# Score products over a head's 32 rows, key and query products in alternating row groups, in a fused two-layer kernel

**Profile.** One profiled execution on the slowest core, in us unless ns is written; L12 is line 12 of the kernel. 1 busy time (PEld: TensorE's weight loads), 2 busy tenths in 40 slices (PEclk: granted clock), 3 DMA queues, 4 the chain that ended last, 5 costly groups with the idle time before them and its releaser, 6 DMA issues.

```text
span 402.7 us, 7402 instructions
## 1 busy us (share of the span) xinstructions
PE 305.1 (76%) x2316; PEld 248.6 (62%) x2317; DVE 263.0 (65%) x874; ACT 202.9 (50%) x411; POOL 156.9 (39%) x279
## 2 busy tenths in 40 slices
PE   1469786271466899999999999987498999999900
PEld 0458774110332678777878787764388899999800
DVE  4647887398994988979789797957366232222216
ACT  1136664364923567566665666555153434534404
POOL 4350111360453401214362726336435645445520
PEclk9869998577558889999999999999599999999965
DMA  7435573555010011001121101001726687877145
GB/s 190 163 130 206 230 272 46 66 83 117 5 39 2 15 34 33 21 21 33 40 57 28 49 20 48 2 29 50 273 59 215 220 250 214 233 245 232 46 160 172
DMA packets 30618, 43.76 MB, mean 109 GB/s; under 512 B 5075, under 2 KB 24086, under 8 KB 30198
## 3 DMA queue, kind: packets, MB, share of 16 engines
q1 hardware_dynamic: 25798, 35.71, 30.7%
q0 software_dynamic: 3008, 6.23, 4.9%
q10 hardware_dynamic: 1776, 1.38, 1.1%
HBM read 21.99 MB, written 15.01 MB: 92 GB/s over the span
## 4 chain that ended last, share of the span: by engine, by line
PE 40%; issue 18%; POOL 17%; DVE 11%; DMA 9%; ACT 2%; POOLq 0%; DVEq 0%; SPq 0%
PE bank L1424 35%; POOL y_rows L655 10%; DMA k_all<-k_hi 4%; POOL sorted_rows L604 2%; DVE nmax L1166 2%; POOL k_all L315 2%; DMA y_in<-y_rows 2%; DMA xg<-sorted_rows 1%; DVE xn L913 1%; DMA sorted_rows<-token_row,place 1%; PE bank L1672 1%; PE bank L1450 1%; POOL x L545 1%; DMA x<-in_x 1%; PE bank L1684 1%
## 5 line engine op out<-in xcount | busy, mean ns | idle before, releaser
L818 ACT ACTIVATE probs<-bank 128x512 f32<-128x512 f32 x128 | 71.0, 597 | 44.0 <-PE bank L1424 43.8
L1166 DVE TENSOR_REDUCE nmax<-bank 128x2 f32<-128x512 f32 x128 | 81.8, 679 | 4.9 <-PE bank L1424 4.2
L829 ACT ACTIVATE hid<-bank,wbuf 128x256 f32<-128x256 f32 x92 | 39.6, 475 | 52.8 <-PE bank L1424 52.8
L655 POOL DMA_INDIRECT y_rows<-yout,to_row x46 | 44.1, 958 | 39.2 <-DVE yout L1373 31.3
L1424 PE MATMUL bank<-q_st,k_quad 128*128 128x256 f32 x256 | 55.9, 308 | 0.8 <-ACT probs L818 0.7
L1424 PE MATMUL bank<-k_quad,q_st 128*128 128x256 f32 x256 | 53.6, 295 | 2.0 <-DVE nmax L1166 0.8
L1424 PE MATMUL bank<-xg_t,wbuf 128*128 128x256 f32 x184 | 45.3, 391 | 2.4 <-issue 1.8
L1424 PEld LDWEIGHTS bank<-q_st,k_quad 128*128 128x128 f32 x256 | 38.6, 192 | 11.9 <-ACT probs L818 11.2
L1424 PE MATMUL bank<-wbuf,hid 128*128 128x128 f32 x368 | 45.1, 276 | 0.6 <-DVE yout L1373 0.5
L1424 PEld LDWEIGHTS bank<-wbuf,hid 128*128 128x128 f32 x368 | 43.0, 192 | 1.1 <-DVE yout L1373 1.0
L1424 PEld LDWEIGHTS bank<-k_quad,q_st 128*128 128x128 f32 x256 | 40.5, 197 | 4.4 <-DVE nmax L1166 2.6
(11 more groups left out here) (237 smaller groups left out, 581.4 us busy)
## 6 DMA issues: line engine op xcount, KB each, us to landing
wbuf<-in_moe_pack SPq DMA_DIRECT2D x23, 578.0 KB, 4.0
sorted_rows<-zeros SPq DMA_DIRECT2D x15, 572.0 KB, 4.1
k_quad<-k_all SPq DMA_DIRECT2D x64, 48.0 KB
xg<-sorted_rows SPq DMA_DIRECT2D x23, 132.0 KB, 3.4
ctx_in<-in_ctx SPq DMA_DIRECT2D x8, 128.0 KB, 2.8
x<-in_x SPq DMA_DIRECT2D x4, 256.0 KB, 5.0
k_all<-k_hi SPq DMA_DIRECT2D x16, 64.0 KB
k_all<-k_lo SPq DMA_DIRECT2D x16, 64.0 KB
```

Of the source, the lines that this page charges most:

```text
L655: pool.indirect_dma_start(out=y_rows[:, :], out_offset=bass.IndirectOffsetOnAxis(ap=to_row[n % 4][:, i:i + 1], axis=0), in_=yout[n % 3][:, ...
L818: act.activation(probs[quad % 2][:, j, :, :], bank[2 + j % 2][:, :] .rearrange("p (r s) -> p r s", r=2), ACT.Exp, scale=SC1)\
L829: act.activation(hid[n % 2][:, ch, :], bank[ch][:, 0:SLOT], ACT.Gelu, bias=wbuf[n % WB][:, B1P + ch:B1P + ch + 1]).then_inc(sem("gelued"), 1)
L1166: dve.tensor_reduce(nmax[m.par][:, gp, qt, :, j], bank[QUERY_BANKS[u % 3]][:, :].rearrange("p (r s) -> p r s", r=2), AX.X, ALU.max, negate ...
```

**Old kernel.**

- time, median of three (each): 405.3 us (403.82, 410.04, 405.3)
- span of the profiled execution, which is all that is recorded of its time: 402.7 us
- TensorE busy: 305.1 us (76%)
- VectorE busy: 263.0 us (65%)
- ScalarE busy: 202.9 us (50%)
- GpSimd busy: 156.9 us (39%)
- products by query, first to last start: 130.3 to 261.6 us
- products by key, first to last start: 141.0 to 276.0 us
- granted TensorE clock, 150 to 270 us: 1.00

**Reference program.**

```python
def _L1_xattn_ref(Q, K, V, Wq, bq, Wk, bk, Wv, bv, We, be):
    q = (Q @ Wq + bq).reshape(B, L, H, E)      # H = 16 heads, E = 8
    k = (K @ Wk + bk).reshape(B, S, H, E)
    v = (V @ Wv + bv).reshape(B, S, H, E)
    scale = 1.0 / np.sqrt(E)
    scores = jnp.einsum('blhe,bshe->bhls', q, k)
    A = jax.nn.softmax(scale * scores, axis=-1)
    out = jnp.einsum('bhls,bshd->blhd', A, v).reshape(B, L, H * E)
    return out @ We + be
...
x = x + jnp.tanh(g_xattn[1]) * _L1_xattn_ref(_layernorm(x, axis=-1), ctx_1024, ctx_1024, ...)
```

**Change tried.** The score products contract over the 32 partitions of one head alone. `k_quad`, the constant `in_quad`, the copies that set it and the DMAs that fill it are gone; the products read the keys in `k_all`, whose four groups GpSimd first sets to 1.0. Within a slot the products are issued as key, query, key, query; the two kinds belong to neighbouring slots, and so to different groups of 32 partitions. Waits for the rows of `k_all` move to GpSimd and TensorE.

```diff
--- before.py
+++ after.py
@@ -174,7 +174,6 @@
         wait_taker = sb("wait_taker", [P, 4])
         silu_first = sb("silu_first", [P, 1])
         exp_first = sb("exp_first", [P, 1])
-        in_quad = sb("in_quad", [P, QUADS])
         mv1 = sb("mv_first", [P, TILES, 2])
         rstd1 = sb("rstd_first", [P, TILES])
         wq_in = sb("wq_in", [P, 2 * CH, DM])
@@ -276,7 +275,6 @@
         c = ExitStack()
 
 
-        k_quad = [sb(f"k_quad{i}", [P, QUADS, GROUPS, SEQ], F32R, c) for i in range(2)]
         q_st = [sb(f"q_st{i}", [P, GROUPS, SEQ], F32R, c) for i in range(2)]
         v_st = [sb(f"v_st{i}", [P, 2, BLK], scope=c) for i in range(2)]
         probs = [sb(f"probs{i}", [P, QUADS, 2, SEQ], scope=c) for i in range(2)]
@@ -392,30 +390,10 @@
               .then_inc(sem("wc_landed"), 16)
 
 
+            sp.wait_ge(sem("k_ones"), GROUPS)
             sp.wait_ge(sem("k_split"), 2 * BATCH)
             for s in range(2):
                 slot_keys(sp, s)
-
-            def stage_k(s, gp):
-
-                wait(sp, sem("st_done"), 16 * s.n - 24 + 8 * gp)
-                for j in range(QUADS):
-                    r0 = 32 * j
-                    sp.dma_start(k_quad[s.par][r0:r0 + MROW, j, 2 * gp:2 * gp + 2, :].bitcast(F32),
-                                 k_all[r0:r0 + MROW, 2 * gp:2 * gp + 2, ds(s.n * SEQ, SEQ)].bitcast(F32))\
-                      .then_inc(sem(f"k_staged{s.par}{gp}"), 16)
-
-            wait_slots(sp)
-            sp.wait_ge(sem("k_quad_set"), QUADS)
-            stage_k(Step(0, 0, BATCH), 0)
-            stage_k(Step(0, 0, BATCH), 1)
-            sp.wait_ge(sem("k_quad_set"), 2 * QUADS)
-            stage_k(Step(0, 1, BATCH), 0)
-            stage_k(Step(0, 1, BATCH), 1)
-
-            for n in range(2, BATCH):
-                stage_k(Step(0, n, BATCH), 0)
-                stage_k(Step(0, n, BATCH), 1)
 
             def load_weights(n):
 
@@ -506,6 +484,8 @@
             for k in range(TILES // BT):
                 rstd_of(LN1 + k + 1, mv1[:, BT * k:BT * k + BT, :], var_eps[k % 2], rstd1[:, BT * k:BT * k + BT], BT)
             pool.memset(we_pad[:, :, :], 0.0).then_inc(sem("consts_set"), 1)
+            for g in range(GROUPS):
+                pool.memset(k_all[:, g, :].bitcast(F32), 1.0).then_inc(sem("k_ones"), 1)
 
             pool.wait_ge(sem("v_w"), 4)
             for k in range(2 * CH):
@@ -531,6 +511,7 @@
             pool.partition_all_reduce(amax0[:, 9:10], amax0[:, 8:9], P, bass.bass_isa.ReduceOp.max)\
                 .then_inc(sem("gmax"), 1)
 
+            pool.wait_ge(sem("k_ones"), GROUPS)
             pool.wait_ge(sem("k_split"), 2 * BATCH)
             slot_keys(pool, 2)
             pool.wait_ge(sem("amax_done"), 2)
@@ -551,6 +532,7 @@
                 rstd_of(LN3 + k + 1, mv[k % 2], var_eps[k % 2], rstd[k % 2], BT)
 
             pool.wait_ge(sem("q_split"), 2 * NBLK)
+            wait_slots(pool)
             for i in range(2):
 
                 pool.memset(v_st[i][:, :, :], 0.0).then_inc(sem("v_ones"), 1)
@@ -751,17 +733,6 @@
                     act.activation(h[0:w, c0:c0 + BLK], h[0:w, c0:c0 + BLK], ACT.Identity,
                                    bias=magic[0:w, 0:1], scale=smalls[0:w, 3:4]).then_inc(sem("h_scaled"), 1)
 
-            def set_k_quad(i):
-
-                for j in range(QUADS):
-                    act.activation(k_quad[i][:, j, :, :].rearrange("p g s -> p (g s)"),
-                                   in_quad[:, j:j + 1].broadcast_to([P, GROUPS * SEQ]), ACT.Copy)\
-                       .then_inc(sem("k_quad_set"), 1)
-
-
-            wait_slots(act)
-            act.wait_ge(sem("v_const"), 5)
-            set_k_quad(0)
             for k in range(NBLK):
                 act.wait_ge(sem("xn3_turned"), k + 1)
                 if k >= 2:
@@ -796,8 +767,6 @@
                     if m.valid and k == 5:
                         take_q(m, 1)
                         if is_step(s, -1):
-                            set_k_quad(1)
-
                             act.activation(exp_first[:, :], eps[:, 0:1], ACT.Exp)
                     if is_step(s, BATCH) and k == 4:
                         act.activation(gelu_first[:, :], eps[:, 0:1], ACT.Gelu)
@@ -880,8 +849,6 @@
 
                 dve.wait_ge(sem("p_zero"), 5)
                 dve.wait_ge(sem("v_const"), 4)
-                dve.tensor_reduce(in_quad[:, :], ident[:, :].rearrange("p (j c) -> p j c", j=QUADS), AX.X, ALU.max)\
-                   .then_inc(sem("v_const"), 1)
                 dve.tensor_copy(ident_b[:, :], ident[:, :]).then_inc(sem("v_const"), 1)
                 dve.tensor_copy(ident_r[:, :], ident[:, :]).then_inc(sem("v_const"), 1)
                 iv = ident[:, :].rearrange("p (g j e) -> p g j e", g=GROUPS, e=HD)
@@ -1493,7 +1460,7 @@
 
 
             pe.wait_ge(sem("w_rounded"), 2)
-            pe.wait_ge(sem("v_const"), 10)
+            pe.wait_ge(sem("v_const"), 9)
             pe.wait_ge(sem("cx_ready"), BATCH)
             pe.wait_ge(sem("qk0_ready"), BATCH)
             wg_ps = bank[0][:, :].bitcast(BF16)
@@ -1565,6 +1532,7 @@
 
 
             pe.wait_ge(sem("q_split"), 2 * NBLK)
+            wait_slots(pe)
 
             def step_c(s):
                 m, o = s + 1, s + (-1)
@@ -1581,31 +1549,39 @@
                                  q_lo[:, ds(b.n * SEQ, SEQ)], start=False)
                     ins.then_inc(sem("q_slotted"), 1)
 
-                def by_query(u):
-
-                    gp, qt, j = u // 8, u // 4 % 2, u % 4
-                    if u % 8 == 0:
-                        pe.wait_ge(sem("q_staged"), 2 * m.n + gp + 1)
-                        pe.wait_ge(sem(f"k_staged{m.par}{gp}"), 64 * (m.half + 1))
-
-                    wait(pe, sem("s_maxed"), 16 * m.n + (u - 2 if u else 0))
-                    for r in range(2):
-                        g = 2 * gp + r
-                        ins = mm(bank[QUERY_BANKS[u % 3]][:, r * SEQ:(r + 1) * SEQ],
-                                 q_st[m.par][:, g, qt * P:(qt + 1) * P], k_quad[m.par][:, j, g, :])
-                    ins.then_inc(sem("s_done"), 1)
-
-                def by_key(u):
-
-                    gp, kt, j = u // 8, u // 4 % 2, u % 4
-                    if u % 8 == 0:
-                        pe.wait_ge(sem("q_shifted"), 2 * s.n + gp + 1)
-                    wait(pe, sem("exped"), 16 * s.n + u - 1)
-                    for r in range(2):
-                        g = 2 * gp + r
-                        ins = mm(bank[2 + u % 2][:, r * SEQ:(r + 1) * SEQ],
-                                 k_quad[s.par][:, j, g, kt * P:(kt + 1) * P], q_st[s.par][:, g, :])
-                    ins.then_inc(sem("st_done"), 1)
+                def keys_of(b, u, r):
+
+                    j, g = u % 4, 2 * (u // 8) + r
+                    return k_all[32 * j:32 * j + 32, g, b.n * SEQ:(b.n + 1) * SEQ]
+
+                def queries_of(b, u, r):
+
+                    j, g = u % 4, 2 * (u // 8) + r
+                    return q_st[b.par][32 * j:32 * j + 32, g, :]
+
+                def by_query(u, r):
+
+                    gp, qt = u // 8, u // 4 % 2
+                    if r == 0:
+                        if u % 8 == 0:
+                            pe.wait_ge(sem("q_staged"), 2 * m.n + gp + 1)
+                        wait(pe, sem("s_maxed"), 16 * m.n + (u - 2 if u else 0))
+                    ins = mm(bank[QUERY_BANKS[u % 3]][:, r * SEQ:(r + 1) * SEQ],
+                             queries_of(m, u, r)[:, qt * P:(qt + 1) * P], keys_of(m, u, r))
+                    if r == 1:
+                        ins.then_inc(sem("s_done"), 1)
+
+                def by_key(u, r):
+
+                    gp, kt = u // 8, u // 4 % 2
+                    if r == 0:
+                        if u % 8 == 0:
+                            pe.wait_ge(sem("q_shifted"), 2 * s.n + gp + 1)
+                        wait(pe, sem("exped"), 16 * s.n + u - 1)
+                    ins = mm(bank[2 + u % 2][:, r * SEQ:(r + 1) * SEQ],
+                             keys_of(s, u, r)[:, kt * P:(kt + 1) * P], queries_of(s, u, r))
+                    if r == 1:
+                        ins.then_inc(sem("st_done"), 1)
 
                 def attend(quad, r):
 
@@ -1704,10 +1680,11 @@
                         for i in range(2):
                             ins = pe.transpose(bank[7][:, P * i:P * i + P], token_row[o.n % 3][:, i, 0, 0:DM], ident[:, :])
                         ins.then_inc(sem("xn4_turned"), 1)
-                    if s.valid and k < 16:
-                        by_key(k)
-                    if m.valid and 0 <= k - QUERY_LAG < 16:
-                        by_query(k - QUERY_LAG)
+                    for r in range(2):
+                        if s.valid and k < 16:
+                            by_key(k, r)
+                        if m.valid and 0 <= k - QUERY_LAG < 16:
+                            by_query(k - QUERY_LAG, r)
                     if s.valid and k >= 4 + 1 and k % 4 == 1:
                         attend(k // 4 - 1, 0)
```

**Effect.** The edit cost 12.5% of the run time.

The changed kernel takes 459.0 us (median of four) where the kernel before took 406.1 us beside it: the ratio is 1.125, with a 95% interval of 1.119 to 1.132. The profiled execution took 457.5 us, with a span of 455.8 us where before had 402.7 us. Of the 53.1 us, 3.5 us are there when the products by query begin (133.8 us in place of 130.3 us). From there to the last product by key it takes 195.0 us in place of 145.7 us, which is 49.3 us more; the rest of the span behind it, 127.0 us in place of 126.7 us, is as long as before. So the loss lies in the attention stage. From 150 to 270 us the mean granted clock is 0.64, where it was 1.00.

The account below looks back on a forecast made before the run. The prediction took TensorE to be busy without a gap in the attention stage, with VectorE nearly as full; 405.3 - 3.5 - 1 was given as about 400.5 us, range 394 to 406 us.

Parts of the forecast that it names:

- the slots: Attention stage: two key and two query products start as pairs 0.24 us apart; 16 of these take 8 us a step.
- the value products: Attention stage, in the wait before the shift of the queries: the last ones take 1.07 us, which stay.
- VectorE's waits: Attention stage: VectorE waits for TensorE 1.20 us before the query shift, 0.81 us before the reciprocal; at most 14 us to gain.
- the sum: Whole kernel: 405.3 us less 3.5 us for overlapped steps and 1 us for the last step, about 400.5 us.
- busy without a gap: Attention stage: TensorE was taken to have no idle time, with the chain of waits mostly along it.
- The way to the slow side: Attention stage: switches between 32 and 128 rows drain TensorE, no overlap, about 1 us a step more, 413 us; chance 0.07 of over 2% slower.
- VectorE is nearly full: Attention stage: VectorE takes four maxima back to back in 2.47 us, so little of TensorE's saving reaches the end.
- The gain there: Overlapped attention steps: 0.5 us a step, 3.5 us over seven steps.
- Half of the score time: Attention stage: with full overlap of row groups, about 4 us a step leaves TensorE's list.
- The fills: GpSimd setting the key groups: 8192 elements a partition take some 7.8 us, within the 8.51 us it waits anyway.

**Why the prediction was wrong.**

**The main cause.** The change took 459.0 us in place of 406.1 us because TensorE runs most of the attention stage at half its clock: from 150 to 270 us the mean granted clock is 0.64, where it was 1.00 before. With the contraction cut from 128 to 32 rows and nothing else changed, the kernel took 456.0 us, and the trace of one execution (467.2 us) shows the size: one step took 16.9 us nearly all at 1.00, and the four after it took 29.0 us each at 0.50. In the kernel before a step takes 17.95 us at 1.00. The stage of eight steps takes 49.3 us longer in the changed kernel, which spends part of it at either level.

**The step that failed: times of the full clock were carried over.** The forecast read the slots (0.5 us of score products each), the value products (1.07 us) and VectorE's waits from a stage whose clock was 1.00, and put them into the sum as if the clock did not depend on the products themselves. No term stood for the clock, and the range, 394 to 406 us, had no room for it. The forecast also took TensorE to be busy without a gap; it has one wait of 0.95 us in a step, for the gates, and at that wait the changed kernel loses the clock. The Trainium skill says in "TensorE: Matmul & The Clock Gate", Part 1, that the clock has two levels and follows how busy the engine has been recently. This trace agrees on the two levels, 0.50 and 1.00, but the busy time of the profile does not tell which of them is granted: from 156 to 168 us TensorE was busy without a gap and the clock stayed at 0.50.

**The way to the slow side had the wrong mechanism.** The forecast named one, with a time of 413 us: drains at changes of tile height, without overlap. The direction was right and the mechanism was not the one that made the loss. The drains are real: at full clock the four turns of the maxima (small transposing products over all 128 rows) hold TensorE 0.20 us longer among short products than among full ones. In the kernel before they start at 203.39 us and the next product at 203.78 us; after the change it is 256.06 and 256.65 us.

```profile
203.39 0.56 PE L1424 MATMUL bank<-ident_r,neg_max_pad 128*128 128x128 f32 x4
203.78 0.45 PE L1424 MATMUL bank<-q_st,k_quad 128*128 128x256 f32 x2
```

```profile
256.06 0.66 PE L1391 MATMUL bank<-ident_r,neg_max_pad 128*128 128x128 f32 x4
256.65 0.38 PE L1391 MATMUL bank<-q_st,k_all 32*128 32x256 f32 x1
```

The Trainium skill says in "TensorEngine Tiling (Array Packing)", Key Properties, that a change of tiling mode drains the engine; these rows agree, with 0.20 us from the start of the turns to the product behind them. But at full clock a step with 32 rows is still 1.1 us shorter than before with those drains in it.

**What was right.** VectorE is nearly full at full clock, so little of TensorE's saving reaches the end: in the changed kernel's stretches at 1.00 VectorE is busy 3.72 and 3.93 us of 4. TensorE is as busy there, 4.00 and 3.78 us, so which of the two bounds the step is not shown. The gain there was put at 0.5 us a step, and is 1.1 us (16.03 to 14.97 us from reciprocal to shift, in the first such step, with 32 rows and the old order). Half of the score time, 0.25 us of 0.5 us a slot, was to leave TensorE's list if the overlap were full; at full clock four products take 0.43 us (255.06 to 255.49 us) where a slot stands alone, and eight take 0.68 us (251.62 to 252.30 us) where two follow each other, so some of that saving did not come. The fills took 7.05 us for the 7.8 us that were estimated, and stayed inside GpSimd's wait. The terms of the sum add up to 400.8 us, not to the 400.5 us that were given. The first product by query started 3.5 us later, at 133.8 us. Part of that is variation: in the profiled executions of the five kernels with the old early part it starts at 130.3 to 132.3 us, in the five with the new one at 132.1 to 135.4 us.

**What holds the clock, as far as the runs show.** It isn't the alternating order: with full-height products in that order the kernel took 408.4 us, at 1.00. It isn't the overlap: with the products of a slot forced into one row group, one behind the other, it took 498.5 us, and the clock never left 0.50 in the stage. The rows matter: with the old order and the same places of the shape changes, the mean clock over the whole span was 0.70 to 0.75 in the four executions with 32 rows, 0.78 to 0.81 in the four with 64 rows (443.5 us), and 0.87 to 0.90 in the kernel before with 128. Half as many short products again gave no clear answer: two executions took some 458 us, with later stretches at 0.94 and 0.96, and two some 518 us. Work that changes the tile shape costs time: full-height fillers between the pairs, 32 a step, led to 673.0 us at 0.50 throughout. Whether the changes of shape also take clock away, apart from the rows, is not shown; the attempt to have fewer of them (465.7 us) added waits of its own and decides nothing. Why products over fewer rows lose the clock stays open.

**Where the clock falls.** Once a step TensorE waits 0.95 us for the gates, and with full-height products it keeps 1.00 through all six such waits, in the old order and in the alternating one. In the overlapped steps of the changed kernel the clock comes back four times, at about 183, 235, 252 and 306 us, each time while TensorE is busy without a gap, and each time it falls again 0.5 to 1.0 us after the end of the next wait for the gates. One of these waits, and the granted clock behind it:

```profile
264.39 0.63 PE L1648 MATMUL bank<-ident,av 128*128 128x128 f32 x4 [0.95 <-DVE gates L1211]
```

```profile
264.00:266.00 2.00, 1.61 (x13) 1.25 (x14) 1.19 (x5) 0.51 (x2) 1.97 (x5) 0.84 0.24 74
266.00:268.00 2.00, 2.00 (x10) 1.55 (x11) 1.90 (x11) 1.26 (x4) 0.27 (x3) 0.50 0.02 2
```

With 32 rows in the old order the one such wait that was reached at 1.00 ended it, with 64 rows five of six did, with more short products three of five. So the short rows and this wait go together. The way back took 7 to 41 us in the changed kernel; with 32 rows in the old order four full steps at 0.50 followed the fall, in the execution of 467.2 us. No run took the wait away, so it isn't shown that the clock would then stay.

**What to carry to other kernels.**

Before a contraction is cut to fewer rows, look at the granted clock of the stage and at the waits in it, and ask what would hold the clock afterwards: a saving on TensorE is worth little where another engine is nearly as full (1.1 us a step here), and the halved clock cost ten times that (11 us a step, 29.0 us in place of 17.95 us). Padded full-height products can be the cheaper choice. Extra full-height products among short ones were no cure here, since each change of shape cost about 0.30 us at half clock.

**What the runs showed of the hardware.**

The busy time of TensorE in a profile does not tell its clock: it was 100% busy for 12 us at 0.50. A change between 32 rows and 128 rows cost about 0.30 us at half clock. Two products over 32 rows in different row groups did run at once: both kinds start at 255.06 us, at full clock.

```profile
255.06 0.38 PE L1391 MATMUL bank<-q_st,k_all 32*128 32x256 f32 x1
255.06 0.38 PE L1391 MATMUL bank<-k_all,q_st 32*128 32x256 f32 x1
```

Products over 32 rows are not barred from the full clock, but hold it badly: the same program ran one step nearly all at 1.00 and the next ones at 0.50. A wait of 0.95 us once a step left the clock at 1.00 six times out of six with 128 rows, and was followed by a fall four times out of four in the changed kernel with 32.
